# Routing of a mixture layer done in groups of four batches inside the phase before it, rows scattered from SBUF to fixed places

**Profiler page.** How to read it: one execution, slowest core, us unless ns; L and a number is a source line. 1 busy time by engine, 2 the same in 40 slices (tenths; PEclk the granted TensorE clock), 3 DMA queues, 4 the chain that set the end, 5 groups by cost and what they waited for, 6 DMA issues and landing times. The chain is left out here.

```text
span 2700.5 us, 41919 instructions
## 1 busy us (share of the span) xinstructions
PE 2232.5 (83%) x14919; PEld 1873.0 (69%) x14919; DVE 1473.5 (55%) x3741; ACT 990.9 (37%) x2496; POOL 547.2 (20%) x976
## 2 busy tenths in 40 slices
PE   3998999899889999999971039999996889889992
PEld 2776777777777777877640039999995678667781
DVE  3477788778768778878863214444442455511102
ACT  0345545554545545545540013333331434311110
POOL 0222222222222222322210530000000334300004
PEclk7999999999999999999995569999997999889996
DMA  5001010111011101011007630000003233152314
GB/s 169 18 8 39 24 39 28 35 31 38 24 38 40 40 25 42 25 38 34 27 29 280 183 101 19 19 19 20 19 17 103 83 93 95 44 147 92 94 48 117
DMA packets 148217, 160.90 MB, mean 60 GB/s; under 512 B 24000, under 2 KB 138336, under 8 KB 147888
## 3 DMA queue, kind: packets, MB, share of 16 engines
q1 hardware_dynamic: 136336, 140.77, 17.3%
q0 software_dynamic: 6144, 14.72, 1.8%
q10 hardware_dynamic: 5536, 2.76, 0.4%
HBM read 107.68 MB, written 50.52 MB: 59 GB/s over the span
## 5 line engine op out<-in xcount | busy, mean ns | idle before, releaser
L1888 ACT ACTIVATE experts_moe_hiddenT<-experts_moe_h_ps,experts_moe_bias 128x128 f32<-128x128 f32 x504 | 143.7, 368 | 305.1 <-PE experts_moe_h_ps L1846 305.1
L1846 PEld LDWEIGHTS experts_moe_h_ps<-experts_moe_xT,experts_moe_w_now 128*128 128x128 f32 x2016 | 236.9, 194 | 5.7 <-DVE experts_moe_xT L1900 2.5
L1846 PE MATMUL experts_moe_h_ps<-experts_moe_xT,experts_moe_w_now 128*128 128x128 f32 x2016 | 237.6, 277 | 1.9 <-DVE experts_moe_xT L1900 1.9
L1858 PE MATMUL experts_moe_o_ps<-weights_w_out,experts_moe_hiddenT 128*128 x1008 | 227.9, 380 | 0.0
L1858 PEld LDWEIGHTS experts_moe_o_ps<-weights_w_out,experts_moe_hiddenT 128*128 128x128 f32 x1008 | 187.0, 190 | 22.5
L2555 PE MATMUL experts_o_ps<-experts_w,experts_hT 128*112 128x256 f32 x640 | 139.5, 379 | 0.0
L2573 ACT ACTIVATE experts_hT<-experts_h_ps 128x224 f32<-128x224 f32 (+1 forms) x128 | 51.7, 404 | 228.5 <-PE experts_h_ps L2543 228.5
L2555 PEld LDWEIGHTS experts_o_ps<-experts_w,experts_hT 128*112 128x112 f32 x640 | 112.8, 177 | 24.1
L2543 PE MATMUL experts_h_ps<-experts_xT,experts_w 128*128 128x224 f32 (+1 forms) x512 | 123.3, 402 | 0.0
L1864 PE MATMUL experts_moe_h_ps<-all_ident,weights_b_fc 64*128 64x64 f32 x1 | 0.4, 361 | 146.7 <-PEq L76 146.7
L789 PE MATMUL one_ps_s<-one_s_keys,one_s_qT 128*112 128x448 f32 x256 | 120.4, 552 | 0.0
(11 more groups left out here) (413 smaller groups left out, 5422.1 us busy)
## 6 DMA issues: line engine op xcount, KB each, us to landing
experts_w<-in_L_ffn_W_dram SPq DMA_DIRECT2D x16, 1024.0 KB, 6.1
one_ctx<-in_ctx_dram SPq DMA_DIRECT2D x32, 375.0 KB
four_ctx<-in_ctx_dram SPq DMA_DIRECT2D x32, 375.0 KB
weights_w_fc<-in_L_ffn_w_fc_dram SPq DMA_DIRECT2D x8, 1024.0 KB, 14.0
weights_w_out<-in_L_ffn_w_fcproj_dram SPq DMA_DIRECT2D x8, 1024.0 KB, 12.5
scratch_moe_x<-all_zeros SPq DMA_DIRECT2D x32, 253.0 KB
experts_moe_rows<-scratch_moe_x SPq DMA_DIRECT2D x63, 128.5 KB, 2.0
scatter_scatter_rows<-scratch_moe_in SPq DMA_DIRECT2D x64, 112.0 KB, 3.5
```

The source lines that it names most:

```text
L1846: mm = pe.matmul(h_ps[use % 4][:, f % 4 * P:(f % 4 + 1) * P], w_now[:, j % 2, c, f * P:(f + 1) * P], xT[:, j % 2, c * P:(c + 1) * P], star ...
L1858: mm = pe.matmul(o_ps[j % 2][:, 0:D], hT[:, j % 2, f * P:(f + 1) * P], w_out[:, bass.ds(e, 1), f, :].rearrange("p o n -> p (o n)"), start= ...
L1888: s.activation(hT[:, j % 2, f * P:(f + 1) * P], h_ps[use % 4][:, f % 4 * P:(f % 4 + 1) * P], ACT.Gelu_apprx_tanh, bias=bias[:, j % 2, f:f ...
```

**Timings so far.**

- time, median of 3 runs: 2703.95 us (2700.75 to 2711.93)
- the profiled execution, time and span: 2702.22 us, 2700.5 us
- TensorE matmuls busy: 2232.5 us, 83%
- VectorE busy: 1473.5 us, 55%
- ScalarE busy: 990.9 us, 37%
- GpSimd busy: 547.2 us, 20%
- scatter to `moe_x2`: 64 transfers, 2.7 us each to landing

**Reference program.**

```python
def _attention(x, w_qkv, b_qkv, w_proj, b_proj):
    ...
    att = jnp.einsum('bhqd,bhkd->bhqk', q, k) / hd ** 0.5
    mask = jnp.tril(jnp.ones((1, 1, t, t), bool))
    att = jnp.where(mask, att, jnp.finfo(jnp.float32).min)
    att = jax.nn.softmax(att, axis=-1)
    y = jnp.einsum('bhqk,bhkd->bhqd', att, v)
    ...
def _moe(x, w_gate, b_gate, w_fc, b_fc, w_fcproj, b_fcproj):
    ...
    logits = xf @ w_gate + b_gate
    probs = jax.nn.softmax(logits, axis=-1)
    top_p, top_i = jax.lax.top_k(probs, K)
    out = jnp.zeros((bt, n), xf.dtype)
    expert_mask = jnp.transpose(jax.nn.one_hot(top_i, E), (2, 1, 0))
    rows = jnp.arange(bt)
    for e in range(E):
        active = expert_mask[e]
        mask = active.any(axis=0)
        cumsum = jnp.cumsum(mask) - 1
        indices = jnp.where(mask, cumsum, -1)
        sel = jnp.where(mask[:, None], xf, 0.0)
        h = jax.nn.gelu(sel @ w_fc[e] + b_fc[e], approximate=True)
        eo = h @ w_fcproj[e] + b_fcproj[e]
        rp = jnp.where(mask[:, None], top_p[rows, jnp.argmax(active, axis=0)][:, None], 0.0)
        out = out.at[indices].add(eo * rp)
    return out.reshape(b, t, n)
```

**Modification.**

- The routing of layer 2 becomes a section r2 of the first pipeline. It runs once in four batches, about 30 VectorE steps that each wait for the one before, one exponential on ScalarE and five matmuls on TensorE that continue the running count of each expert.
- Each expert owns a fixed stretch of `PLACES` rows in `moe_x2`, so that the place of a row is known before all are counted. GpSimd scatters the rows of the four batches straight from SBUF, two scatters a batch; a row carries three more columns (both weights in a form from which the experts' phase picks its own, and the row's first expert). The stores of `moe_in`, the 8 MB of zeros stored in the first phase and the fetches of rows are gone.
- A short `phase_plan_two` counts the blocks, loads the experts' weights and scatters 128 rows of zeros behind the last row of each expert. The experts' phase reads the place of each block from a table and computes the weight of each row with two small VectorE steps a block.
- In the attention the masked keys of a block are 4 heads wide and no longer 8: the queries are kept in two halves with zeros in the other half. The scores' buffer holds 5 rounds of 4 heads and no longer whole batches.
- The tables of order of the first phase and of the phase of layer 3 are both new.

```diff
+PLACES = TOKENS + BLK
+ROW2 = D + 3
...
+WIDE = 5
 VH = 32
...
+SPARE_ROWS = E * CAP // B
+Y_DEPTH = 8
 
 
...
         pe.matmul(ps[0:T, 0:4 * T], k['ident16'][0:T, 0:T], W['causal16'][:, :], start=True, stop=False)
-        pe.matmul(ps[0:T, 0:4 * T], own(L, h, 's2_qT')[:, c * T:(c + 1) * T],
-                  L['s2_keys'][:, c, (r % 2) * 4 * T:(r % 2 + 1) * 4 * T], start=False, stop=True
+        pe.matmul(ps[0:T, 0:4 * T], L['s2_qT'][:, r % 2, c * T:(c + 1) * T], L['s2_keys'][:, c, :],
+                  start=False, stop=True
                   ).then_inc(h.sem('s2_scores'), 1)
...
     yield
-    copy_biased(s, h, h.at('s2_qk'), own(L, h, 's2_qT'), ps[:, 0:KD * T], W['bq2'], 's2_q')
+    s.wait_ge(*h.at('s2_qk'))
+    for half in range(2):
+        rows = slice(64 * half, 64 * half + 64)
+        for c in range(KD):
+            last = s.activation(L['s2_qT'][rows, half, c * T:(c + 1) * T], ps[rows, c * T:(c + 1) * T], ACT.Identity,
+                                bias=W['bq2'][rows, c:c + 1])
...
-                               kT.unsqueeze(1).broadcast_to([P, CH, T]), W['bk2'][:, c:c + 1],
-                               W['headmask'][:, :].unsqueeze(2).broadcast_to([P, CH, T]), ALU.add, ALU.mult
+        v.scalar_tensor_tensor(L['s2_keys'][:, c, :].rearrange("p (j t) -> p j t", j=4),
+                               kT.unsqueeze(1).broadcast_to([P, 4, T]), W['bk2'][:, c:c + 1],
+                               W['headmask'][:, 0:4].unsqueeze(2).broadcast_to([P, 4, T]), ALU.add, ALU.mult
                                ).then_inc(h.sem('s2_keys'), 1)
     by_head = own(L, h, 's2_small')
...
-        v.tensor_tensor(own(L, h, 's2_wide')[:, r * 4 * T:(r + 1) * 4 * T].rearrange("p (j t) -> p j t", j=4),
+        if 4 * h.batch + r >= WIDE:
+            v.wait_ge(h.sem('m2_turned'), 4 * h.batch + r - WIDE + 1)
+        v.tensor_tensor(round_of(L, h, r).rearrange("p (j t) -> p j t", j=4),
                         scores, by_head[:, 4 * r:4 * r + 4].unsqueeze(2).broadcast_to([T, 4, T]), ALU.subtract
                         ).then_inc(h.sem('s2_shifted'), 1)
...
-    sync.dma_start(scratch['moe_x2'][b * BASE_ROWS:(b + 1) * BASE_ROWS, :].rearrange("(p j) w -> p j w", j=2),
-                   k['zeros'][0:BASE_ROWS // 2, :].unsqueeze(1).broadcast_to([BASE_ROWS // 2, 2, D + 1])
-                   ).then_inc(k['zeroed'], 16)
     sync.dma_start(scratch['moe_x3'][b * SPARE_ROWS:(b + 1) * SPARE_ROWS, :].rearrange("(p j) w -> p j w", j=2),
                    k['zeros'][0:SPARE_ROWS // 2, 0:D].unsqueeze(1).broadcast_to([SPARE_ROWS // 2, 2, D])
                    ).then_inc(k['zeroed'], 16)
-    yield
-    sync.wait_ge(*h.at('m2_normed'))
-    sync.dma_start(scratch['moe_in'][b * T:(b + 1) * T, :], own(L, h, 'm2_y')
-                   ).then_inc(h.sem(f'moe_in_out{h.par}'), 16)
 
...
     pe.wait_ge(*h.at('m2_copied', 3))
     pe.wait_ge(*h.at('s2_v'))
     wait_past(pe, h, 'm2_logits', 1)
+    if h.batch and h.batch % TOGETHER == 0:
...
-    if h.batch >= 2:
-        v.wait_ge(*h.paired('moe_in_out', 2))
-    normed_to(v, h, 'm2', L, res, own(L, h, 'm2_y'))
+    if h.batch >= Y_DEPTH:
+        v.wait_ge(*sent(k, (h.batch - Y_DEPTH) // TOGETHER))
+    normed_to(v, h, 'm2', L, res, own(L, h, 'm2_y')[:, 0:D])
...
+TOGETHER = 4
+R2_SHIFTED, R2_TAKEN, R2_PLACED, R2_INDEXED, R2_STEPS = 2, 17, 24, 30, 30
+
+
+def sent(k, g):
+
+    return k['pool_dma'][f'scattered2{g % 2}'], 32 * TOGETHER * (g // 2 + 1)
+
+
+def ranks_of(pe, k, ps, taken, counted, n):
+
+    pe.matmul(ps[0:T, 0:n * E], k['tri'][0:T, 0:T], taken.rearrange("p b e -> p (b e)"), start=True, stop=False)
+    for b in range(n - 1):
+        later = n - 1 - b
+        pe.matmul(ps[0:T, (b + 1) * E:n * E].rearrange("p (b e) -> p b e", e=E), k['ones'][0:T, 0:T],
+                  taken[:, b:b + 1, :].broadcast_to([T, later, E]), start=False, stop=False)
+    return pe.matmul(ps[0:T, 0:n * E].rearrange("p (b e) -> p b e", e=E), k['ones'][0:T, 0:T],
+                     counted.unsqueeze(1).broadcast_to([T, n, E]), start=False, stop=True)
+
+
+def spread(ap, shape):
+
+    return ap.unsqueeze(2).broadcast_to(shape)
+
+
+def ends_group(h):
+
+    return h.batch % TOGETHER == TOGETHER - 1
+
+
+def r2_tensor(pe, h, a, k, W, L, scratch):
+    if not ends_group(h):
+        return
+    g = h.batch // TOGETHER
+    yield
+    pe.wait_ge(h.sem('r2_step'), R2_STEPS * g + R2_TAKEN)
+    pe.wait_ge(*h.at('m2_logits'))
+    ranks_of(pe, k, L['ps_m2b'], L['r2_taken'][:, :, :], k['counted'][:, g % 2, :], TOGETHER
+             ).then_inc(h.sem('r2_ranked'), 1)
+
+
+def r2_scalar(s, h, a, k, W, L, scratch):
+    if not ends_group(h):
+        return
+    g = h.batch // TOGETHER
+    p = k['logits2'][:, TOGETHER * g:TOGETHER * (g + 1), :]
+    yield
+    s.wait_ge(h.sem('r2_step'), R2_STEPS * g + R2_SHIFTED)
+    s.activation(p, p, ACT.Exp).then_inc(h.sem('r2_exp'), 1)
+
+
+def r2_gpsimd(gp, h, a, k, W, L, scratch):
+    if not ends_group(h):
+        return
+    g = h.batch // TOGETHER
+    for b in range(TOGETHER * g, TOGETHER * (g + 1)):
+        for c in range(2):
+            yield
+            gp.wait_ge(h.sem('r2_step'), R2_STEPS * g + R2_INDEXED)
+            gp.indirect_dma_start(scratch['moe_x2'],
+                                  bass.IndirectOffsetOnAxis(ap=L['r2_index'][:, c, b:b + 1], axis=0),
+                                  L['m2_y'][:, b % Y_DEPTH, :], None
+                                  ).then_inc(k['pool_dma'][f'scattered2{g % 2}'], 16)
+
+
+def r2_vector(v, h, a, k, W, L, scratch):
+    if not ends_group(h):
+        return
+    g = h.batch // TOGETHER
+    lo, n = TOGETHER * g, TOGETHER
+    full = [T, n, E]
+    p = k['logits2'][:, lo:lo + n, :]
+    eq, tmp, taken = L['r2_eq'][:, :, :], L['r2_tmp'][:, :, :], L['r2_taken'][:, :, :]
+    hots = [L[f'r2_oh{c}'][:, :, :] for c in range(2)]
+    top, total, pm0, pm1, prio0, prio1, gain, slot0, slot1 = (L['r2_small'][:, i, :] for i in range(9))
+    row = L['m2_y'][:, lo % Y_DEPTH:lo % Y_DEPTH + n, :]
+    gate = k['gate'][0:T, 6:7]
+    at = [R2_STEPS * g]
+
+    def done(ins):
+        at[0] += 1
+        ins.then_inc(h.sem('r2_step'), 1)
+        v.wait_ge(h.sem('r2_step'), at[0])
+
+    def reached(step):
+        assert at[0] == R2_STEPS * g + step, (at[0] - R2_STEPS * g, step)
+
+    yield
+    v.wait_ge(*h.at('m2_logits'))
+    done(v.tensor_reduce(top, p, AX.X, ALU.max))
+    done(v.tensor_tensor(p, p, spread(top, full), ALU.subtract))
+    reached(R2_SHIFTED)
+    yield
+    v.wait_ge(h.sem('r2_exp'), g + 1)
+    done(v.tensor_reduce(total, p, AX.X, ALU.add))
+    done(v.reciprocal(total, total))
+    done(v.tensor_tensor(p, p, spread(total, full), ALU.mult))
+    for c, (pm, prio) in enumerate(((pm0, prio0), (pm1, prio1))):
+        yield
+        done(v.tensor_reduce(pm, p, AX.X, ALU.max))
+        done(v.tensor_tensor(eq, p, spread(pm, full), ALU.is_equal))
+        done(v.tensor_tensor(eq, eq, W['rank'][:, :].unsqueeze(1).broadcast_to(full), ALU.mult))
+        yield
+        done(v.tensor_reduce(prio, eq, AX.X, ALU.max))
+        done(v.tensor_tensor(hots[c], eq, spread(prio, full), ALU.is_equal))
+        if c == 0:
+            done(v.scalar_tensor_tensor(p, hots[0], -2.0, p, ALU.mult, ALU.add))
+    done(v.tensor_tensor(taken, hots[0], hots[1], ALU.add))
+    reached(R2_TAKEN)
+    yield
+    done(v.tensor_reduce(L['r2_count'][:, :], taken.rearrange("p b e -> p e b"), AX.X, ALU.add))
+    done(v.tensor_tensor(k['counted'][:, (g + 1) % 2, :], k['counted'][:, g % 2, :], L['r2_count'][:, :], ALU.add))
+    done(v.tensor_scalar(row[:, :, D], pm1, gate, None, ALU.mult))
+    yield
+    done(v.tensor_tensor(gain, pm0, pm1, ALU.subtract))
+    done(v.tensor_scalar(row[:, :, D + 1], gain, gate, None, ALU.mult))
+    done(v.tensor_scalar(row[:, :, D + 2], prio0, -1.0, float(E), ALU.mult, ALU.add))
+    yield
+    v.wait_ge(h.sem('r2_ranked'), g + 1)
+    done(v.tensor_tensor(tmp, L['ps_m2b'][0:T, 0:n * E].rearrange("p (b e) -> p b e", e=E),
+                         W['base2'][:, :].unsqueeze(1).broadcast_to(full), ALU.add))
+    reached(R2_PLACED)
+    for c, slot in enumerate((slot0, slot1)):
+        yield
+        done(v.tensor_tensor(hots[c], hots[c], tmp, ALU.mult))
+        done(v.tensor_reduce(slot, hots[c], AX.X, ALU.add))
+        done(v.tensor_copy(L['r2_index'][:, c, lo:lo + n], slot))
+    reached(R2_INDEXED)
 
 
...
+                sync.dma_start(scratch['moe_x2'][E * PLACES:E * PLACES + BLK, :], k['zeros'][:, :]
+                               ).then_inc(k['zeroed'], 16)
...
+def phase_plan_two(nc, a, k, scratch, K2, prefetch):
+
+    NJ = TOKENS // BLK
     with ExitStack() as stack:
+        m = Machine(nc, stack, 'plan2')
+        iota_i, iota = m.sb('iota_i', [P, 128], I32), m.sb('iota', [P, 128])
+        place_i, place = m.sb('place_i', [P, E], I32), m.sb('place', [P, E])
+        count, blocks, blocks_to, ones8 = (m.sb(name, [P, E]) for name in ('count', 'blocks', 'blocks_to', 'ones8'))
```

(167 more changed lines are left out.)

168 lines of the change are left out of this document (22 added, 146 removed), and 624 rows, old and new, of tables (FIRST_ORDER, FOURTH_ORDER).

**Forecast.** TensorE was taken to pace the first phase (busy 590 of 640 us), with a 169 us gap behind it where TensorE idles. The sum was 2704 - 84 (gap) + 12 (first phase) = 2632 us, range 2600 to 2668 us.

**Effect.** The kernel now needs 3.7% less time.

The changed kernel takes 2607.05 us (2602.89 to 2608.79, 4 runs) and the kernel before 2706.34 us beside it: a ratio of 0.963, 95% interval 0.961 to 0.966. The change takes off about 99 us.

The account below looks back on a forecast made before the run.

Parts of the forecast that it names:

- gap behind the first phase: From the last logits to the experts' first hidden matmul: 85 us in place of 169, a gain of 84.
- a first phase longer by 12 us: First phase, paced by TensorE: short matmuls added by seven earlier groups lengthen it by 12 us.
- last phases without a change: The last two phases of the kernel: no change in time.
- routing of the last group: After the last logits: about 30 small VectorE steps, some 0.2 us each with their waits, 7 us.
- its eight scatters: After the last group's routing, before the experts: eight scatters of its rows, 10 us.
- the change of block: Between the last group's scatters and the weights' load: the same change of block as before, 7 us.
- from the first issue of the weights to the first fetch of rows: In the gap before the experts: loading the expert weights takes 57 us by the old queue.
- to the first matmul: At the end of the gap: 4 us from the first rows to the first hidden matmul.
- eight scatters of zeros: In the gap before the experts: they hide behind the weights' load, as the routing steps did.
- narrow key tiles: First phase: 0.5 us off each of 64 writes of 1.14 us; VectorE isn't the bound, and routing steps use it up.
- matmuls of seven groups: First phase, on TensorE: about five short matmuls per earlier group, some 2 us a group, 12 us.
- way to a slower time: Serial routing steps and scatters stall chains between engines by over 10 us a group: 2720 us; slower by over 0.5%, chance 0.02.

**Why the prediction was right in direction and range, and wrong in its parts.**

The forecast was 2632 us with a range of 2600 to 2668 us; 2607 us were measured, against 2706 us before. Three terms made it up: a gap behind the first phase shorter by 84 us, a first phase longer by 12 us, and last phases without a change. Each was off. That the time fell into the range is in part luck: the first phase missed by 42 us one way, the gap by 11 and the last phases by 7 us the other way.

**The gap behind the first phase: mechanism right, 73 us where 84 were forecast.** The main cause of the gain is that fetching and scattering the rows of 64 copies no longer stands between the weights' load and the experts. With that phase left out of the kernel before, so that the experts worked on zeros, the gap from the last logits to the first hidden matmul fell from 168.8 to 73.7 us and the kernel took 2616 us against 2713. In the changed kernel the gap is 95.9 us, where 85 were forecast. By its timeline: routing of the last group 8.3 us (7 forecast), its eight scatters 9.8 us (10), the change of block 9.6 us (7), from the first issue of the weights to the first fetch of rows 60.9 us (57), and 7.3 us to the first matmul (4). The mis-sized terms are the last three, some 3 us each, and they have different sources.

- The 4 us to the first matmul were read where the last loads of the weights' queue had long landed behind the scatters. Without the scatter phase TensorE waits for them, and this part is 7.3 us in the changed kernel and 8.4 us in the kernel before without that phase.
- The stretch from the weights to the rows was 57.3 us before and 57.7 us with the scatter phase left out, so the missing scatter phase is not what lengthened it to 60.9 us. The forecast hid the eight scatters of zeros behind the weights; but the DMA engines are full there (a busy share of 1.03), and the stretch moved 1.2 MB more at the same 360 GB/s. The eight scatters carry 1.06 MB, which take an estimated 3 us at that rate. No run left them out.
- The change of block was read behind a store, 7.5 us after the last logits. Here it stands behind a scatter and took 9.6 us. Why is open.

**The first phase: wrong in sign, 30 us less where 12 us more were forecast.** The step that failed is what it left out. The forecast counted what the change adds to TensorE and to GpSimd, and of what it removes only the work of the key tiles; the 8.3 MB of zeros and the 3.7 MB of rows stored in that phase had no term, though the change takes them away. They looked cheap: transfers took a tenth of the DMA engines' time there. But the queue was late, not full. The context tile of a batch is loaded only when a slot comes free, some 3 to 6 us before TensorE wants it, and just behind these stores. With the stores left out of the kernel before, its order table and its key tiles as they were, the first phase ended at 1383.1 us in place of 1430.4, 47 us earlier, and TensorE's wait for that tile fell from 28 to 9 us. With them put back into the changed kernel the first phase grew by 60 us, to 1457.3 us, and the wait from 8 to 28 us. The trace of the kernel before had the wait, 31 us in 16 batches, the longest of TensorE's in that phase; the forecast had not looked at it. The new order table and the narrow key tiles are not the cause: alone in the kernel before they gave a first phase of 1456.6 and 1431.2 us, against 1427.6.

In "DMA: Bandwidth & Descriptors", "Queues, rings and completion order", the Trainium skill says that on each DMA engine the descriptors of one queue are taken in ring order. The traces are consistent with it: with two more stores ahead of it the load took 6.8 in place of 6.0 us from issue to first use (medians of the batches in which TensorE waited). It was also issued 0.9 to 1.3 us later, about what issuing the stores ahead of it takes (0.85 us for the zeros and 0.55 us for the rows). Whether the slower landing is the order in the queue or the shared DMA engines was not tried.

**More than the wait itself.** The 47 us are 19 us less waiting for the tile, 12 us less of other waits (5 of them for another load of the same queue), and 16 us in which the same matmuls ran faster. Of the 16 us some 6 may be chance: busy time differed by that much between two profiled executions of the same first phase, while idle time agreed within 0.3 us. In the kernel with the stores put back, TensorE worked at 1.2 in place of 2.4 GHz for about 13 us after one spell with little work, 8 us of them fully busy. Waiting costs again in clock.

**What the change adds to the first phase was sized about right.** The forecast put the matmuls of seven groups at 12 us, and the routing steps and scatters at nothing on the engine that sets the pace (seven groups at the 2 us each that it names are 14 us and not 12). Those matmuls kept TensorE busy for 10.7 us. Between the kernel before without the stores (1383.1 us) and the changed kernel (1397.4 us) lie 14 us, 11 of them busy time and 3 idle time of TensorE. The two differ in the table and the key tiles as well, and profiled executions of the same first phase differ by up to 7 us, so this second figure is a rough one.

**The narrow key tiles: right, worth nothing.** Alone they gave a ratio of 0.9985 (0.996 to 1.001), though each of the 64 key writes fell from 1144 to 678 ns and VectorE's busy time by 28 us. TensorE sets the pace there. This was tried with the stores in place only.

**The last phases: no change forecast, 7 us more in the two profiled executions, some 4 us over all of them.** The new table of the layer 3 phase lets VectorE take the statistics of four batches before it norms the first, and it issues the loads of the second and the fourth of them as the sixth and the eighth. The first tile of that phase was turned 48 us behind the last sum of the experts in place of 31, of which the rest of the kernel gave 10.5 us back. With the old table the part behind the first hidden matmul was 5.7 us shorter in the profiled execution, and 1104.0 to 1109.7 us in six executions against 1111.3 and 1110.0 us with the new; but the total, at a ratio of 0.961 (0.959 to 0.964) against 0.963, does not separate the two.

**The way to a slower time** that was named, serial routing and scatters that stall the chains, did not come: TensorE's waits on the routing step that reads the ranks from PSUM come to 3.8 us in the whole first phase.

**What to carry to other kernels.**

Where the engine that sets the pace waits for a load that is issued just in time, look at what is issued ahead of it on its queue: a store that nobody waits for can cost more than the work that a change adds, even at a tenth of the DMA engines' time. Ask of every transfer that a change removes which load stood behind it, and read the waits of the busiest engine, not only its busy share. An order table made for one set of transfers need not carry over: with the stores still in place the new one made the first phase 29 us and the kernel 20 us slower than the old.

**What the runs showed that was not expected.**

12 MB of stores, spread over 32 batches at a tenth of the DMA engines' time, cost 47 us in one kernel and 60 us in the other. A part of it may be that the zeros, in rows of 1028 bytes, are stored slowly. Where the 8.3 MB stood behind the weights and nothing else ran, the DMA engines were some 95% busy at about 190 GB/s, and TensorE waited 45 us for the experts' rows behind them, where 22 us were expected at the 360 GB/s at which the weights are loaded. Whether the length of the rows or the direction makes the difference was not tried. The busy time in one stretch of it (clock, DMA share and GB/s are the last three numbers):

```profile
1462.00:1470.00 8.00, 0.00 (x0) 0.00 (x0) 0.00 (x0) 0.00 (x0) 0.00 (x0) 0.50 0.95 183
```

At that rate the 253 KB of a batch hold all DMA engines for an estimated 1.4 us. The context tile landed 0.8 us later with the stores (6.8 against 6.0 us), so the sharing of the engines would be enough to explain it, which is not shown.

The time that differs between two executions of the same code lies in TensorE's busy time, and so in its clock: the two of the changed first phase had 106.2 and 106.5 us idle and 1231 and 1237 us busy, the two of the old one 134.2 and 134.1 us idle and 1233 and 1236 us busy. Here idle time is the steadier sign of a change.

GpSimd took 1034 ns for each of its 56 scatters inside the first phase, against 940 ns in the gap behind it, where the other engines are idle: a tenth slower beside busy engines.
